# Attention maxima for four heads at once, softmax sums over added key tiles, and a new instruction order

**Profiler page.** The page is one execution under the profiler, slowest core; times in us unless marked ns, Lnnn a source line. Parts: engine busy times, 40 slices in busy tenths (PEclk is TensorE's granted clock), DMA queues, the critical chain, the costliest instruction groups (busy, mean ns, idle before and its releaser), DMA issues.

```text
span 294.8 us, 5474 instructions; the slowest of 8 cores (282.8 to 294.8 us)
## 1 busy us (share of the span) xinstructions
PE 277.8 (94%) x2032; PEld 204.4 (69%) x2032; DVE 194.6 (66%) x447; ACT 122.6 (42%) x236; POOL 53.1 (18%) x66
## 2 busy tenths in 40 slices
PE   7689999999999999999991999999999999999995
PEld 3378968889768786667541644843566989888894
DVE  0648137868767586987964489786576878585641
ACT  1321344244563334435660454467762334352530
POOL 1550001101100110011000096215142113105000
PEclk9976769999999799999997899999999999999999
DMA  6866937878897901890479910000000001010011
GB/s 148 253 193 145 206 84 154 173 167 176 191 196 158 234 15 36 180 203 15 96 146 216 252 24 2 0 3 0 3 1 0 2 0 38 1 38 0 1 38 36
DMA packets 21837, 28.20 MB, mean 96 GB/s; under 512 B 4157, under 2 KB 11827, under 8 KB 21811
## 3 DMA queue, kind: packets, MB, share of 16 engines
q1 hardware_dynamic: 21427, 27.75, 40.7%
q10 hardware_dynamic: 384, 0.10, 0.2%
HBM read 7.78 MB, written 1.05 MB: 30 GB/s over the span
## 4 chain that ended last, share of the span: by engine, by line
PE 85%; DMA 4%; DVE 4%; SPq 3%; issue 2%; ACT 1%
PE gen L940 24%; PE st L1030 11%; PE sum L1050 8%; PE o L1050 7%; PE gen L1169 7%; PE gen L1000 5%; PE st L940 5%; PE gen L1105 4%; PE st L1169 4%; DMA bouts_sb<-bout 3%; PE gen L997 2%; SPq L470 2%; DVE mx L746 2%; PE gen L1099 2%; DMA stacked<-pack 1%
## 5 line engine op out<-in xcount | busy, mean ns | idle before, releaser
L646 ACT ACTIVATE probs<-st 128x512 f32<-128x512 f32 (+2 forms) x112 | 60.0, 576 | 54.8 <-PE st L1030 50.6
L746 DVE TENSOR_REDUCE mx<-gen 128x1 f32<-128x512 f32 (+3 forms) x110 | 67.7, 672 | 14.7 <-PE gen L1000 11.6
L1030 PE MATMUL st<-stacked 97*128 97x512 f32 (+3 forms) x184 | 46.3, 349 | 5.9 <-issue 5.9
L1030 PEld LDWEIGHTS st<-stacked 97*128 97x128 f32 x184 | 29.4, 199 | 21.4 <-issue 13.6
L560 POOL TENSOR_TENSOR xt_lo<-o_n,xt_hi 128x512 fp32r<-128x512 f32 (+2 forms) x12 | 14.3, 1189 | 149.4 <-DVE xt_hi L781 149.4
L1050 PE MATMUL sum<-probs,ones 128*32 128x512 f32 (+4 forms) x368 | 29.5, 440 | 0.4 <-ACT probs L646 0.4
L1050 PE MATMUL o<-probs,v_sb 128*32 128x512 f32 (+4 forms) x368 | 27.7, 416 | 0.0
L901 DVE SCALAR_TENSOR_TENSOR late<-late 128x256 f32<-128x256 f32 x36 | 15.9, 441 | 11.9 <-ACT late L694 11.8
L1000 PE MATMUL gen<-stacked 96*128 96x512 f32 (+1 forms) x80 | 22.5, 357 | 0.6 <-DMA stacked<-pack 0.6
L1169 PE MATMUL gen<-late 128*128 128x256 f32 x90 | 22.2, 382 | 0.0
L940 PE MATMUL gen<-xt_hi,wl_hi 128*128 128x448 f32 (+3 forms) x44 | 17.7, 402 | 1.3 <-DVE xt_lo L728 1.3
(11 more groups left out here) (194 smaller groups left out, 536.6 us busy)
## 6 DMA issues: line engine op xcount, KB each, us to landing
stacked<-pack SPq DMA_DIRECT2D x144, 128.0 KB, 2.5
late<-winT SPq DMA_DIRECT2D x3, 768.0 KB, 8.4
late<-rw SPq DMA_DIRECT2D x2, 512.0 KB, 5.0
late<-x SPq DMA_DIRECT2D x1, 1024.0 KB, 10.0
late<-rw SPq DMA_DIRECT2D x1, 1024.0 KB, 11.8
out<-late SPq DMA_DIRECT2D x4, 256.0 KB, 2.1
late<-woutT SPq DMA_DIRECT2D x3, 256.0 KB, 8.9
probs<-x SPq DMA_DIRECT2D x1, 512.0 KB, 6.6
```

What stands on the lines that cost most here:

```text
L646: ac.activation(queries(probs[:, (k - 1) % 2, g * BANK:(g + 1) * BANK]), queries(st[:, g % 2 * BANK:(g % 2 + 1) * BANK]), ACT.Exp, scale=S ...
L746: ve.tensor_reduce(mx[:, slot(number(l, u, hg)), t0:t0 + n], bk[:, 0:n * lev.width].rearrange("p (t k) -> p t k", k=lev.width), AX_X, ALU. ...
L1030: last = te.matmul(st[:, c:c + qv], stacked[0:97, slot(h), 0, g, c0 + kt * P:c0 + (kt + 1) * P], stacked[0:97, slot(h), 1, g, c0:c0 + qv], ...
```

**Timings so far.**

- time, median of 3 runs: 299.07 us (297.02 to 299.53)
- profiled execution, its own time: 296.62 us
- its span, slowest core (2): 294.8 us; cores 282.8 to 294.8
- mean granted TensorE clock of that core: 0.953
- busy from 60 to 225 us (levels 1 and 2, mostly): PE 157.5, DVE 120.0, ACT 79.9, POOL 30.4 us
- busy from 225 to 295 us (mostly feed-forward): PE 66.8, DVE 44.4, ACT 24.9, POOL 11.4 us
- chain of waits that ended last: PE 85%, DMA 4%, DVE 4%, SP queue 3%
- PE's longest wait: 5.9 us, ahead of an `ST` product at 156 us, put down to "issue"

**Computes.**

```python
def _mha(x, Win, bin_, Wout, bout):
    qkv = x @ Win.T + bin_                       # 8 heads of 32
    scores = einsum('bqhd,bkhd->bhqk', q, k) * scale
    attn = softmax(scores)
    out = einsum('bhqk,bkhd->bqhd', attn, v)
    return out @ Wout.T + bout
for level in range(3):                           # chunk 128, 256, 512
    stride = chunk - 64
    cur = concatenate([_mha(cur[:, i:i + chunk], *params[level])
                       for i in range(0, L, stride)], axis=1)[:, :L]
    chunk *= 2
x = x + cur
# feed-forward on layernorm(x)
shared = silu(X @ sW1 + sb1) @ sW2 + sb2
activation = sqrt(softplus(X @ routing_W.T + expert_bias))
combine = one_hot(top_k(activation, 2)) * top_vals
y = silu(X @ rW1 + rb1) @ rW2 + rb2              # per expert
x = x + shared + sum_e combine * y
```

**Patch.**

- Maxima: the step `G` replaces four steps `S`. It takes four banks of the ring at once and issues four heads' products side by side, each on its own 32 rows of `pack`, for all groups; the version over `stacked` (96 rows) is gone. VectorE's reductions stay.
- Sums of levels 1 and 2: GpSimd adds two key tiles of probabilities (two of 256 queries within a burst at level 1, two bursts' 512 at level 2) into `acc`, and TensorE multiplies the ones only with the added tile: half as many products. ScalarE's exponential that overwrites a tile of probabilities now also waits for the addition that reads it.
- The rounding of the normalised output moves from VectorE to ScalarE (`NH`), and the inverse is written over `o_n`.
- Feed-forward: the router's logits come out in token rows (x as weights), so that the transposition and ScalarE's copy between go; the bias is added by VectorE. `ct`, `sel` and `b2_st` are padded with zeros from 27 to 128 rows. The factor 0.5 of the second layer's weights moves into `sel`; GpSimd's scaling of those weights goes. The residual's bias is added by four GpSimd steps (`XB`) in place of one.
- `th` has three buffers, not four; `ORDER` is new throughout.

```diff
+TH = 3
+ADDED = (1, 2)
...
-def maxima_of(levels, l, u, hg):
-
-    return [("SP", l, u, hg, c, g) for c in range(len(levels[l].chunks(u))) for g in range(4)]
+def added(levels, l):
+
+    return l in ADDED
+
+
+def summed_at(levels, l, b):
+
+    return not added(levels, l) or levels[l].per_burst > 1 or b % 2 == 1
...
+T1 T0 A1 W4 K0 Q0 K1 G0.0 V00.2 Q1 C1.0 G1.0 C1.1 C1.2 B1 M0 K2 R0 V00.0 Q2 V01.2 M1 R1 A2 ST ST G2.0 ST ST K3 Q3 ST :
+M2 ST R2 ST I ; N ST G3.0 H ; : ST I M3 ST N PO V01.0 C1.3 H B2 R3 K4 Q4 C2.1 ST ST G4.0 ST ST : ; G4.1 ST I ST K5 Q5
...
-FROM_PACK = (0, 1, 2, 3, 4, 5, 8)
...
-        b2_st = sb("b2_st", [C3, D], F32R)
-        sel = sb("sel", [C3, E1], F32R)
-        seltmp = sb("seltmp", [C3, E1])
+        b2_st = sb("b2_st", [P, D], F32R)
+        sel = sb("sel", [P, E1], F32R)
+        seltmp = sb("seltmp", [P, E1])
         b1c = sb("b1c", [P, E1])
         b1h = sb("b1h", [P, E1])
-        ebc = sb("ebc", [E, 1])
+        ebr = sb("ebr", [P, E])
...
+        def acc_half(op):
+
+            return op[4] % 2 if levels[op[1]].per_burst > 1 else 0
+
+        def acc_of(op):
+            return acc[op[5]][:, acc_half(op) * BANK // 2:]
+
+        def acc_read(op):
+
+            n = ps_no[("PS", *op[1:5])]
+            before = [o for o in ps_no if added(levels, o[1]) and ps_no[o] < n
+                      and (levels[op[1]].per_burst == 1 or levels[o[1]].per_burst == 1 or o[4] % 2 == op[4] % 2)]
+            return ps_no[before[-1]] if before else 0
+
+        def adds_of(op):
+
+            _, l, u, hg, b, g = op
+            return ad_no[op] if op in ad_no else ad_no[("ST", l, u, hg, b + 1, g)]
...
+                if op in ad_no:
+
+                    _, l, u, hg, b, g = op
+                    lev, k = levels[l], pv_no[("PV", l, u, hg, b)]
+                    qv = lev.queries(lev.units[u][lev.bursts(u)[b][0][0]])
+                    pool.wait_ge(exp_done, st_no[op])
+                    wait(pool, ps_done, acc_read(op))
+                    if lev.per_burst > 1:
+                        one = probs[:, (k - 1) % 2, g * BANK:g * BANK + qv]
+                        two = probs[:, (k - 1) % 2, g * BANK + lev.width:g * BANK + lev.width + qv]
+                    else:
+                        one, two = (probs[:, (k - n) % 2, g * BANK:g * BANK + qv] for n in (2, 1))
+                    gp.tensor_tensor(acc_of(op)[:, 0:qv], one, two, ALU.add).then_inc(ad_done, 1)
...
+                if op[0] == "XB":
+                    t = 2 * op[1]
                     pool.wait_ge(res_in, 16)
                     pool.wait_ge(f_dve, f_dve_no[("PR",)])
-                    gp.tensor_tensor(x1, x1, bass.AP(tensor=brow[:, :].tensor, offset=brow[:, :].offset,
-                                                     ap=[brow[:, :].ap[0], [0, TT], [1, D]]),
-                                     ALU.add).then_inc(xb_done, 1)
-                    pool.wait_ge(w2_in, 32)
-                    gp.tensor_scalar(w2_sb, w2_sb, 0.5, None, ALU.mult).then_inc(w2_half, 1)
-
-            def expert_op(op):
-                g = op[1] if len(op) > 1 else None
+                    gp.tensor_tensor(x1[:, t:t + 2, :], x1[:, t:t + 2, :],
+                                     bass.AP(tensor=brow[:, :].tensor, offset=brow[:, :].offset,
+                                             ap=[brow[:, :].ap[0], [0, 2], [1, D]]), ALU.add).then_inc(xb_done, 1)
...
+                    if k > 2:
+                        o = bursts[k - 3]
+                        if g == 0:
+                            act.wait_ge(pv_done, k - 2)
+                            if not added(levels, o[0]):
+                                act.wait_ge(ps_done, ps_no[("PS", *o)])
+                        if added(levels, o[0]):
+                            act.wait_ge(ad_done, adds_of(("ST", *o, g)))
...
+                if kind == "NH":
+                    _, l, u, hg = op
+                    cu = levels[l].unit_len(u)
+                    act.wait_ge(on_done, norm_no[("NORM", l, u, hg)])
+                    ac.activation(xt_hi[:, xslot(l + 1), hg, u * BANK:u * BANK + cu], o_n[:, 0:cu],
+                                  ACT.Copy).then_inc(on_hi, 1)
...
-                if op[0] == "LG":
-                    act.wait_ge(f_ready, f_no[op])
-                    ac.activation(lgt[:, :], bank_of(op)[0:E, 0:GN], ACT.Identity, bias=ebc[:, 0:1])\
-                        .then_inc(f_act, 1)
...
-                    ve.tensor_tensor(o_n[:, 0:cu], o_bank[:, 0:cu], rinv[:, 0:cu], ALU.mult).then_inc(on_done, 1)
-                    dve.wait_ge(on_done, norm_no[op])
-                    ve.tensor_copy(xt_hi[:, xslot(l + 1), hg, u * BANK:u * BANK + cu], o_n[:, 0:cu]).then_inc(on_hi, 1)
+                    ve.tensor_tensor(o_n[:, 0:cu], o_bank[:, 0:cu], o_n[:, 0:cu], ALU.mult).then_inc(on_done, 1)
...
+                if op[0] == "LG":
                     dve.wait_ge(f_ready, f_no[op])
-                    ve.tensor_copy(lgp[:, :, 0:E], bank_of(op)[:, 0:GT * E].rearrange("p (t e) -> p t e", t=GT))\
-                        .then_inc(f_dve, 1)
+                    dve.wait_ge(e_in, 16 * 10)
+                    ve.tensor_tensor(lgp[:, :, 0:E], bank_of(op)[:, 0:GT * E].rearrange("p (t e) -> p t e", t=GT),
+                                     bass.AP(tensor=ebr[:, :].tensor, offset=ebr[:, :].offset,
+                                             ap=[ebr[:, :].ap[0], [0, GT], [1, E]]), ALU.add).then_inc(f_dve, 1)
...
-                if kind == "SP":
-                    _, l, u, hg, c, g = op
+                if kind == "SP" and op[5] == 0:
+
+                    _, l, u, hg, c, _ = op
                     lev, h = levels[l], number(l, u, hg)
-                    if h in FROM_PACK:
-                        pe.wait_ge(hi_done, hi_no[("Q", l, u, hg)])
-                    else:
-                        pe.wait_ge(stack_in[slot(h)], STACK * (earlier(h) + 1))
-                    for t, j in enumerate(lev.chunks(u)[c]):
+                    pe.wait_ge(hi_done, hi_no[("Q", l, u, hg)])
+                    for g in range(4):
+                        free((*op[:5], g))
+                    tiles = lev.chunks(u)[c]
+                    for t, j in enumerate(tiles):
                         c0 = j * P // lev.width * lev.width
-                        dst = bk[:, t * lev.width:(t + 1) * lev.width]
-                        if h in FROM_PACK:
+                        for g in range(4):
                             rows = slice(32 * g, 32 * g + 32)
-                            last = te.matmul(dst, pack[rows, h % 2, Q_HI, j * P:(j + 1) * P],
+                            last = te.matmul(bank_of((*op[:5], g))[:, t * lev.width:(t + 1) * lev.width],
+                                             pack[rows, h % 2, Q_HI, j * P:(j + 1) * P],
                                              pack[rows, h % 2, K_HI, c0:c0 + lev.width], start=True, stop=True)
-                        else:
-                            last = te.matmul(dst, stacked[0:96, slot(h), 1, g, j * P:(j + 1) * P],
-                                             stacked[0:96, slot(h), 0, g, c0:c0 + lev.width], start=True, stop=True)
-                    last.then_inc(a_ready, 1)
+                            if t == len(tiles) - 1:
+                                last.then_inc(a_ready, 1)
...
+                    pairs = kind == "PS" and added(levels, l)
+                    if pairs:
+                        pe.wait_ge(ad_done, ad_no[("ST", l, u, hg, b, 3)])
+                    else:
+                        pe.wait_ge(exp_done, st_no[("ST", l, u, hg, b, 3)])
...
+                        if pairs:
+                            if s:
+                                continue
+                            for g in range(4):
+                                last = te.matmul(dst[32 * g:32 * g + 32, col:col + qv], ones[:, :],
+                                                 acc_of(("ST", l, u, hg, b, g))[:, 0:qv],
+                                                 start=(b * lev.per_burst // 2 % (lev.ktiles // 2) == 0),
+                                                 stop=(b * lev.per_burst // 2 % (lev.ktiles // 2) == lev.ktiles // 2 - 1))
+                            continue
...
-                    three_pass(bk[0:E, 0:GN], lambda k: wr_hi[:, k, :], lambda k: wr_lo[:, k, :],
-                               lambda k: x2_hi[:, g % 2, k, :], lambda k: x2_lo[:, g % 2, k, :]).then_inc(f_ready, 1)
-                if op[0] == "LT":
-                    pe.wait_ge(f_act, f_act_no[("LG", g)])
                     for t in range(GT):
-                        last = te.transpose(bk[:, t * E:(t + 1) * E], lgt[:, t * P:(t + 1) * P], ident[0:E, 0:E])
+                        tok = slice(t * P, (t + 1) * P)
+                        last = three_pass(bk[:, t * E:(t + 1) * E], lambda k: x2_hi[:, g % 2, k, tok],
+                                          lambda k: x2_lo[:, g % 2, k, tok],
```

(85 more changed lines are left out.)

51 lines of the change are left out of this document (20 added, 31 removed).

**Forecast.** TensorE was taken as the bound, busy for 277.8 of 294.8 us; sums (about 12), maxima (14 to 18) and padding with router (about 3) take some 30 us off, waits eat 10 to 12, gain about 19: 280 us, range 268 to 292.

**Effect.** Run time went down by 3.1%.

| | before | after |
|---|---|---|
| time, median | 298.28 us (4 runs) | 289.15 us (288.49 to 289.70, 4 runs) |
| ratio to before | | 0.969, 95% interval 0.964 to 0.975 |
| profiled span, slowest core | 294.8 us (core 2) | 287.5 us (core 7) |
| the same core 2 in both | 294.8 us, PE busy 277.8 us | 286.3 us, PE busy 257.0 us |
| granted clock, mean of the 8 cores | 0.962 | 0.954 |

The kernel is 9.1 us faster. Of the two kernels with halved reductions most runs took over 1.5% longer than the fastest, so that experiment also gives means over all runs and cores.

A forecast was written before the change was run, and what follows sets the result against it.

The forecast's parts named there:

- The sums: Products with ones, 16.5 us at 512 columns and 7.6 us at 256: half goes, about 12 us off TensorE.
- holding back the next burst: Level 2: four GpSimd additions (4.8 us) outlast a burst of four exponentials and hold back the next.
- The maxima: Maxima products, four heads overlapping on four row groups: 14 to 18 us saved, with products that already came from the pack.
- the forecast's 0.4 to 0.6: Four heads' maxima products, if overlapping like the products with ones, cost 0.4 to 0.6 us a set, not 1.4.
- Padding the combine products and the router in token rows: Feed-forward: padding the combine products and dropping the router's transposition give about 3 us on TensorE.
- TensorE together: Sums, maxima, padding and router together: TensorE loses some 30 us, not all of it time.
- Waits: Projections waiting behind four-bank sets (2.7 us to drain) and exponentials held by additions eat 10 to 12 us of the 30.
- not 85%: In the middle of the kernel VectorE would go from 73% to about 85% busy.
- The rival, a lower granted clock from short gaps: Levels 1 and 2: additions and reductions pace, TensorE's gaps lower its clock below 0.953; about 306 us; slower: 0.07.

The follow-up runs named there:

- the two kernels with halved reductions: VectorE's maxima read half of each window, exponential scale near zero: changed kernel 277.0 us fastest, others 281.1 to 282.9; kernel before 291.9 to 299.0 us.

**Why the prediction was right, and which of its steps missed.**

The forecast was 280 us in a range of 268 to 292, faster; the kernel took 289.15 us after 298.28. Direction and range held; the gain was 9.1 us, half of the 19 forecast, and it was the width of the range that held it.

**Main cause.** Running four heads' maxima products side by side and halving the products with ones took 21.4 us off TensorE's busy time (276.7 to 255.3 us in the mean of eight cores; 277.8 to 257.0 on the slowest core of before). But TensorE's idle time, the span less its busy time, rose from 13.7 to 28.2 us in the same mean. The main reason is that the four maxima products wait for all four banks at once, so that they alternate with VectorE's reductions. With a wait for each bank alone TensorE was idle for 15.0 us, and the kernel took 280.7 us, 8.5 us less. A second cost is the length of the additions on GpSimd: with each cut to 32 columns the kernel took 281.4 us, 7.8 us less, while TensorE was idle for 25.3 us and busy for 252.6. The two costs were measured one at a time; they may overlap.

**The sums, forecast 12 us off TensorE: right as work, worth nothing as time.** All products with ones went from 29.5 to 17.1 us. With the additions left out the kernel took 289.56 us, the same as with them. The forecast charged the additions with holding back the next burst, as four of them outlast its exponentials. At 512 columns one took 1.29 us and not 1.19, a mean over several shapes, but GpSimd has only 1% of the chain of waits. What the forecast left out is that an addition stops small operations of VectorE beside it: some of 0.17 us took up to 1.30 us, VectorE was busy for 6.8 us more than with short additions, and 4.5 us of what short additions gain lies in the last 44 us of the attention (174 to 218 us), where the feed-forward's router runs beside it. That reading is argued from the traces; no run separates it from the additions' length.

**The maxima, forecast 14 to 18 us off TensorE: more, 20.6 us.** All maxima products took 35.8 us before and 15.2 after; a set of four at 512 columns takes 0.54 us, within the forecast's 0.4 to 0.6. The overlap was inferred from the products with ones, and that held. "TensorEngine Tiling (Array Packing)" of the Trainium skill says, under "PSUM Bottleneck", that tiling does not speed up the reading of PSUM, which may become the bottleneck after a fourfold speedup of TensorE. The trace agrees: a set became 2.6 times as fast (1.40 to 0.54 us), and the reductions' share of the chain of waits went from 2% to 13%. With the products made to take 37 us again, in the same order, the kernel was only 3.8 us slower.

**Padding the combine products and the router in token rows, forecast 3 us: missed, it cost time on TensorE.** The combine products took 7.96 us before and 7.59 after; the last product of each token tile, padded likewise, grew from 381 to 468 ns. The router's eight transpositions, 1.0 us, went, but its logits now take twelve products of 8 columns where there were six of 256, and a product of 8 columns starts 0.11 us after the one before it, as one of 256 does: 1.4 us for a group of 256 tokens in place of 0.9.

**TensorE together, forecast 30 us less: 20.8, the term that was mis-sized.** The busy times of its lines, added up, fell by 30.2 us (319.5 to 289.3), as forecast. But instructions of different lines overlap in time, by 41.7 us before and 32.3 after, and the forecast took the lines' sum for the engine's.

**Waits, forecast 10 to 12 us: near in size, 12.3 us of idle time more on TensorE, but wrong in how they arise.** The forecast had the right facts, a set of four holding the whole ring of banks and 2.7 us of reductions to drain it, but counted them as a wait of what stands behind. What it left out is that products and reductions of successive sets can no longer overlap: 0.65 us from the last reduction of a set to the first of the next (the products take 0.50 of it) plus 2.48 us of reductions, one after the other. VectorE was not saturated: from 60 to 225 us it was busy for 76% of the time, not 85%. Its own idle time between the sets, 0.65 us in the level 2 sets and 20.0 us in all, is what paced it; with a wait for each bank this fell to 9.8 us.

**The rival, a lower granted clock from short gaps: there, but small.** The eight cores' mean went from 0.962 to 0.954, an estimated 2 us, with two stretches of 10 us on the slowest core at 0.50 to 0.70, the first behind 5 us in which TensorE was busy for 3.26. With a wait for each bank alone the mean was 0.966, so an estimated 3 us of the 8.5 us gained there are clock.

**What stays open.** With additions worth nothing and the maxima products slow again, some 4 to 5 us of gain remain. The new order (an estimated 3 to 4 us of feed-forward and attention work moved from the tail into the attention's time) and the rounding moved from VectorE to ScalarE are candidates; neither was tried alone. Nor was the one-bank wait tried together with shorter additions.

**What to carry to other kernels.**

When work on the bound engine is cut to less than half, look at the ring of buffers behind it: if a group takes all of the ring at once, producer and consumer alternate in place of overlapping, and here a wait for each buffer alone was worth as much again as the whole change. Moving work to an idle engine has a price on the engines beside it: 12 us of TensorE's products against some 60 us of GpSimd's additions came out even, and VectorE was busy for 6.8 us more. Work of several lines that overlap in time cannot be added up to the engine's time; 30 us of lines were 21 us of engine. Read the chain's shares before and after: a bound engine's share that falls from 85% to 56% with little gain says that the next saving lies with the engine that took its place.

**What the hardware showed beside that.**

GpSimd's additions slow some of VectorE's operations and not others. The router's operations of 0.17 us that take up to 1.30 us beside an addition are the strongest case. Larger ones show it too. The groups of VectorE, in the changed kernel and then with the additions left out:

```profile
L898 DVE TENSOR_SCALAR xn<-late,mv,rs 128x256 f32<-128x256 f32 x8 | 3.9, 526 | 0.6 <-issue 0.6
...
L872 DVE TENSOR_TENSOR w_lo<-late,w_hi 128x2304 fp32r<-128x2304 f32 x1 | 3.2, 3246 | 0.0
```

```profile
L904 DVE TENSOR_SCALAR xn<-late,mv,rs 128x256 f32<-128x256 f32 x8 | 2.9, 407 | 0.6 <-issue 0.6
...
L878 DVE TENSOR_TENSOR w_lo<-late,w_hi 128x2304 fp32r<-128x2304 f32 x1 | 2.6, 2559 | 0.0
```

Both read and write SBUF only and take 27 to 29% longer in the mean of their group; the reductions, which read PSUM, keep their 674 ns. VectorE was busy for 197.1 us with the additions and 190.5 without. "SBUF — State Buffer" of the Trainium skill, section "SBUF: two separate sides", has VectorE's operations with two SBUF inputs, or in a two-port mode, and GpSimd's exclude each other on a port pair for the whole instruction; this trace agrees with that for the operations shown, and the router's delayed ones end with the addition beside them.
